# Cross-attention on one NeuronCore: key tiles taken in pairs, with the projections between the two weighings

## The chip, the core and the metric

The kernel runs on one core of a Trainium2 chip. The metric is device time in microseconds (us) of one execution. In the profile PE is TensorE's matmuls, PEld its weight loads, DVE is VectorE, ACT is ScalarE, POOL is GpSimd, and SP is SyncE, whose queue issues the DMAs.

## What is computed

The reference is a chain of residual blocks over `x` of shape (16, 256, 128), with a context `ctx_512` of shape (16, 1601, 64). Two of the blocks hold cross-attention, which is what the change touches. The two have 16 heads each, 256 queries and 1601 keys per batch:

```
q = heads(x @ Wq); k = heads(ctx @ Wk); v = heads(ctx @ Wv)
a = softmax(q @ k.T / sqrt(D))          # 1601 keys
y = concat_heads(a @ v) @ Wo            # then bias and residual
```

D is 8 in the first layer (called c0 here, `small` in the code) and 32 in the second (c1). The rest (self-attention, feed-forward blocks, norms, a quantized feed-forward) is not touched.

## The kernel before

`cross_attention` runs 64 steps in each layer: 16 batches times 4 groups of 4 heads. The 1601 keys are cut into 13 tiles of 128 (the last has 65), and a step has 13 rounds `q` = 0 to 12. All engines walk the same order, written out by hand. A Python loop writes 16 steps (4 batches), which a hardware loop repeats; the last 16 steps are written out again.

What TensorE does in a round, each with the letter that the text uses:

- **S** (`score`, L2476 in c0, L2480 in c1): scores of a key tile against all queries of four heads, into one of two PSUM slots `psS`. It waits until the exponential of the tile two earlier is done, since that frees the slot. Round q scores tile q + 1.
- **M** (`score_maxima`, L2450): two jobs of scores for the *next* step, queries on the partitions, from which DVE takes the row maxima (L2670). Each job takes a slot of the ring `psA`, which has three slots; a job waits for the slot that the third job before it used. Round 9 has two jobs of narrow matmuls. Rounds 10 to 12 work for the step after the next, and in round 10 the first of them waits in c1 until the stacked query and the first piece of the stacked keys of that step have landed (`q_stacked`, `k_stacked[0]`).
- **W** (`weigh`, L2493): exponentials of tile q times the values, four heads side by side, each in 32 columns of the array, summed in `psO` over the 13 tiles. It waits for the exponential of tile q.
- **A** (`add_rows`, L2500, c1 alone): row sums of the exponentials, with four 32-column matmuls as in W. Tiles 9 to 12 have one each, and at round 12 one more takes the sum that POOL has made of tiles 0 to 8.
- **R** (`maxima_rows`, L2464, round 11): puts the finished maxima into rows 96 and 97 of the queries.
- **O** (`output`, L2517): output projection of the batch before, in steps with g = 0 (the first group of a batch).

Projections for later steps or batches stand behind W of their round: **Q** (`query`, L2412), **K** (`keys`, L2424, two halves) and **V** (`values`, L2439, two halves). K and V contract over 64 rows, two chunks side by side in the array. K and V take two ring slots each, Q takes one. In c0 keys and query are made in steps with g = 1 and values in steps with g = 2, for the next batch; in c1 every step makes all of them (keys and query for the step two later, values for the next).

The other engines:

- ACT takes the exponential of each tile (`exp`, L2318), copies the high part of each K and Q job (L2281, L2283) and the values of V (L2308). Its stream is in order: in round q first the exponential of tile q + 1, then the copies.
- DVE takes the maxima, makes the low parts of K and Q (L2645, L2647), which frees their slots, and in steps with g = 0 inverts the sums (`invert`, L2696, at round 2) and spreads them (`spread_sums`, L2703, at rounds 3 and 5).
- POOL in c1 adds the exponentials of tiles 0 to 8 (L2234). An exponential whose buffer (one of four) holds a tile that POOL reads waits for that addition.
- SP, in c1, writes the finished query to DRAM (L2095), reads it back stacked (3 DMAs, L2099), and copies the keys into their stacked form in three pieces of 12 DMAs (L2110). Piece 0 waits until tiles 0 to 3 of the step are scored, piece 1 until tiles 4 to 7 are, and piece 2 until all are. In steps with g = 0 three loads of the context come ahead (L2080 to L2084). In c0 this is done once per batch (`stack_batch`).

The rounds of the projections are constants:

```python
if small:
    Q_AT, KEYS_AT, VALUES_AT, UNIT_STEPS, VALUE_STEPS = 1, (0, 4), (0, 4), (1,), (2,)
else:
    Q_AT, KEYS_AT, VALUES_AT, UNIT_STEPS, VALUE_STEPS = 1, (0, 7), (3, 5), (0, 1, 2, 3), (0, 1, 2, 3)
```

Of the kernel before, what the change touches and what calls it, by code (L numbers as in the profile page):

```python
# [1859 lines left out]
def cross_attention(nc, r, name, w, *, D, kv_src, resid, dest):  # L1860
# [3 lines left out]
    KT = len(kts)  # L1864
# [27 lines left out]


    if small:
        Q_AT, KEYS_AT, VALUES_AT, UNIT_STEPS, VALUE_STEPS = 1, (0, 4), (0, 4), (1,), (2,)
    else:
        Q_AT, KEYS_AT, VALUES_AT, UNIT_STEPS, VALUE_STEPS = 1, (0, 7), (3, 5), (0, 1, 2, 3), (0, 1, 2, 3)
    OUT_AT = 8 if small else 12
    ROWS_AT = 11
    UJ = 5  # L1900
    VJ = len(chunks)
# [53 lines left out]
    with nc.cleanup_on_exit(), ExitStack() as ctx:  # L1955
# [29 lines left out]
        maxima = sb("maxima", [P, QT, HG, 4])  # L1985
# [64 lines left out]
        with nc.Block() as block:  # L2050
            @block.sync
            def _(sp):
# [79 lines left out]
                def step(t, k, last):  # L2132
# [4 lines left out]
                    for q in range(KT):  # L2137
# [19 lines left out]
                        if at.values and q in VALUES_AT:  # L2157
                            ring.take(2)
                        if at.out and q == OUT_AT:
                            ring.take()  # L2160
# [111 lines left out]
            @block.scalar  # L2272
            def _(act):
                ring = Ring(SLOTS, jobs_of_turn + PAD)
                nc.scalar.sem_inc(exped, SR)
                nc.scalar.sem_inc(y_out, 1)

                def high(dst, src, n):

                    if small:  # L2280
                        nc.scalar.activation(dst, src, ACT.Identity, bias=bias[:, n:n + 1]).then_inc(high_made, 1)  # L2281
                    else:
                        nc.scalar.activation(dst, src, ACT.Copy).then_inc(high_made, 1)  # L2283

                def query_high():

                    job = ring.take()
                    act.wait_ge(full[job[0]], filled(job))
                    high(QP[:, 0, :], psA[:, job[0], 0:T], 0)

                def keys_high(half):

                    for c in (2 * half, 2 * half + 1):
                        a, n = chunks[c]
                        job = ring.take()
                        act.wait_ge(full[job[0]], filled(job))
                        high(KP[:, 0, a:a + n], psA[:, job[0], 0:n], 1)

                def values_of(pair, slot):

                    for c in (2 * pair, 2 * pair + 1):
                        kt, end = 4 * c, min(4 * c + 4, KT)
                        n = kts[kt][1]
                        job = ring.take()
                        act.wait_ge(full[job[0]], filled(job))
                        src = psA[0:n, job[0], 0:(end - kt) * P].rearrange("p (k h d) -> p k h d", k=end - kt, d=D)
                        out = V[slot][0:n, kt * HEADS * VC:end * HEADS * VC].rearrange("p (k h c) -> p k h c", k=end - kt, c=VC)
                        nc.scalar.activation(out[:, :, :, 0:D], src, ACT.Copy).then_inc(free[job[0]], 1)  # L2308

                def exp(s, k, kt):  # L2310

                    n = kts[kt][1]
                    i = KT * s + kt
                    act.wait_ge(scored, i + 1)
                    act.wait_ge(pv, i + 1)
                    if (kt - ER) % KT in pooled:
                        act.wait_ge(added, all_added(s, kt - ER))
                    nc.scalar.activation(E[0:n, (k * KT + kt) % ER, :, :], psS[0:n, (k * KT + kt) % SR, :, :],  # L2318
                                         ACT.Exp, scale=scale).then_inc(exped, 1)

                def step(t, k, last):
                    at = At(t, k, last)
                    for q in range(KT):
                        if q < KT - 1:
                            exp(at.s, k, q + 1)
                        elif at.next_step:
                            exp(at.s + 1, k + 1, 0)
                        if q == ROWS_AT and at.next_step:
                            ring.take(ROW_JOBS)
                        ring.take(len(maxima_of(at, q)[1]))  # L2330
                        if at.units and q == KEYS_AT[0]:
                            if small:
                                act.wait_ge(written, WRITES * at.u)
                            else:
                                for piece in range(2):
                                    act.wait_ge(k_stacked[piece][at.before], 16 * K_DMAS * (at.before_fills + 1))
                            keys_high(0)
                        if at.units and q == Q_AT:
                            act.wait_ge(written, WRITES * at.u)
                            query_high()  # L2340
                        if at.units and q == KEYS_AT[1]:
                            if not small:
                                act.wait_ge(k_stacked[2][at.before], 16 * K_DMAS * (at.before_fills + 1))
                            keys_high(1)
                        if at.values and q in VALUES_AT:
                            act.wait_ge(pv, ER + KT * at.s)
                            values_of(VALUES_AT.index(q), at.value_slot)
                        if at.out and q == OUT_AT:
                            out_job = ring.take()
                    act.wait_ge(pv, ER + KT * (at.s + 1))  # L2350
                    if at.out:
                        act.wait_ge(full[out_job[0]], filled(out_job))
                    if small:
                        nc.scalar.activation(Y[:, at.g, :], psO[:, 0, :], ACT.Copy).then_inc(y_out, 1)  # L2354
                    else:
                        if at.g > 0:
                            act.wait_ge(summed, 1 + at.b * SUMS + at.g)
                        nc.scalar.activation(Y[:, at.g:at.g + 2, :], psO[:, :, :], ACT.Copy).then_inc(y_out, 1)

                def body(t, last):  # L2360
                    ring.turn(t)
                    for k in range(1, LAST + (0 if last else 1)):
                        step(t, k, last)
                    if not last:
                        ring.take(PAD)
                        ring.done()

                act.wait_ge(cleared, n_first)
                for u in range(AHEAD):
                    if u > 0:  # L2370
                        for piece in range(2):
                            act.wait_ge(k_stacked[piece][0], 16 * K_DMAS)
                    keys_high(0)
                    if u > 0:
                        act.wait_ge(written, WRITES * u)
                    query_high()
                    if u > 0:
                        act.wait_ge(k_stacked[2][0], 16 * K_DMAS)
                    keys_high(1)
                    if u == 0:  # L2380
                        for pair in range(2):
                            values_of(pair, 0)
                ring.take(NM + ROW_JOBS + EARLY + 1)
                exp(0, 0, 0)
                step(0, 0, False)
                with act.Fori(0, TURNS - 1) as t:
                    body(t, False)
                body(TURNS - 1, True)

            @block.tensor  # L2390
            def _(pe):
# [147 lines left out]
                def step(t, k, last):  # L2539
                    at = At(t, k, last)  # L2540
                    for q in range(KT):
                        if q == ROWS_AT and at.next_step:
                            rows = maxima_rows(at.s + 1)
                        if q < KT - 1:
                            score(at.s, k, *at.unit(0)[0:2], q + 1)
                        elif at.next_step:
                            for job in rows:
                                pe.wait_ge(free[job[0]], emptied(job))
                            score(at.s + 1, k + 1, *at.unit(1)[0:2], 0)
                        maxima(at, q)  # L2550
                        if pooled and q not in pooled and q > 0:
                            tile_sums(at, k, q)
                        if at.out and q == OUT_AT == KT - 1:
                            output(at.b - 1)
                        if pooled and q == KT - 1:
                            pe.wait_ge(added, all_added(at.s, pooled[-1]))
                            add_rows(at.g, sums[:, :, :], P).then_inc(sums_used, 1)
                        weigh(at, k, q)
                        group = 0 if small else (k + 2) % NG
                        kv_slot = at.batch_of_unit % 2  # L2560
                        if at.units and q == KEYS_AT[0]:
# [58 lines left out]
            def _(dve):  # L2620
# [106 lines left out]
                def step(t, k, last):  # L2727
                    at = At(t, k, last)
                    for q in range(KT):
# [15 lines left out]
                        if at.values and q in VALUES_AT:  # L2745
                            ring.take(2)
                        if at.out and q == OUT_AT:
                            output(at.b - 1)
# [773 lines left out]
```

## Time and profile before

| | us |
|---|---|
| median of 3 runs | 6788.2 (6781.35 to 6813.71) |
| the profiled execution | 6774.6, span 6772.9 |
| PE busy over the span | 5281.6 (78%) |
| DVE, ACT, POOL busy | 4062.4, 2685.9, 1840.7 |
| stretch of c0 | about 848 to 2488 |
| stretch of c1 | about 4138 to 6263 |

The span is the time from the first to the last instruction of the profiled execution. A row of the timeline gives the start in us, the duration, the engine, the line, the operation, what is written and read, and the count of instructions merged into the row; in brackets stand the idle time of the engine before it and what ended it. Durations of matmuls are modelled and overlap, so the text works with distances between starts.

### The profile page before, as it was taken

Reading aid. Unit: us, or ns where it says so; the run is one execution under the profiler, and the core shown is the slowest. Engines: PE = TensorE matmul, PEld = TensorE weight load, DVE = VectorE, ACT = ScalarE, POOL = GpSimd, SP = SyncE. Lnnn points to the kernel's source line nnn. Section 1 sums busy time; section 2 is a strip of 40 time slices with the busy share of each in tenths; the row PEclk is TensorE's granted clock in tenths of the full one; section 3 lists DMA queues with packets and bytes.
Section 4 is the critical chain, followed back from the end, with each engine's and each line's share of the span. In section 5 each row is a group of like instructions: output and inputs, shape, how many; then the busy total and the mean of one; then the engine's idle time right before and its main releaser. Section 6 shows DMA issues by size and latency. Waiting matters only on the chain. (4 is left out here: it accounts for less than half of the span.)

```text
span 6772.9 us, 118841 instructions
## 1 busy us (share of the span) xinstructions
PE 5281.6 (78%) x40849; PEld 3232.4 (48%) x40849; DVE 4062.4 (60%) x8634; ACT 2685.9 (40%) x3382; POOL 1840.7 (27%) x1602
## 2 busy tenths in 40 slices
PE   4777499999999977227777647999999999999541
PEld 3555355555555535114555434555555555555311
DVE  4555577777777753644444445666666666665348
ACT  1222155555555542212222223555555555555220
POOL 1000000000000002212222213565565666666100
PEclk9777699999999987557777777999999999999765
DMA  1111121212212200334444204333333334332000
GB/s 35 28 28 28 42 55 39 63 47 47 63 32 62 60 4 0 78 68 93 93 93 102 57 1 98 99 100 94 98 100 97 96 99 101 95 99 68 7 0 12
DMA packets 330669, 420.03 MB, mean 62 GB/s; under 512 B 95432, under 2 KB 213072, under 8 KB 328144
## 3 DMA queue, kind: packets, MB, share of 16 engines
q1 hardware_dynamic: 328912, 407.29, 25.1%
q10 hardware_dynamic: 1280, 6.56, 0.4%
q8 instruction: 278, 4.55, 0.3%
q14 instruction: 199, 1.63, 0.1%
HBM read 160.55 MB, written 95.70 MB: 38 GB/s over the span
## 5 line engine op out<-in xcount | busy, mean ns | idle before, releaser
L2670 DVE TENSOR_REDUCE c_maxima<-c_psA 128x1 f32<-128x512 f32 (+1 forms) x3328 | 2081.2, 665 | 865.8 <-PE c_psA L2450 850.8
L2318 ACT ACTIVATE YT<-c_psS 128x1024 f32<-128x1024 f32 (+1 forms) x1664 | 1703.3, 1024 | 1181.6 <-PE c_psS L2476 650.5
L2450 PE MATMUL c_psA<-c_KS,c_QS 96*128 96x512 f32 (+1 forms) x4096 | 1197.9, 381 | 120.8 <-DVE c_KP L2647 63.0
L2234 POOL TENSOR_TENSOR c_sums<-c_sums,YT 128x1024 f32<-128x1024 f32 x448 | 1061.8, 2370 | 170.7 <-ACT YT L2318 100.8
L2450 PEld LDWEIGHTS c_psA<-c_KS,c_QS 96*128 96x128 f32 x4096 | 692.1, 193 | 329.4 <-DVE c_KP L2647 103.4
L2493 PE MATMUL c_psO<-YT,XO 128*32 128x256 f32 (+1 forms) x9984 | 796.7, 391 | 3.2 <-ACT YT L2318 3.0
L2480 PE MATMUL c_psS<-c_QS,c_KS 98*128 98x256 f32 (+1 forms) x3328 | 625.5, 310 | 7.6 <-issue 7.6
L2476 PE MATMUL c_psS<-c_QS,c_KS 98*128 98x512 f32 (+1 forms) x1664 | 613.2, 450 | 8.2 <-issue 8.2
L2480 PEld LDWEIGHTS c_psS<-c_QS,c_KS 98*128 98x128 f32 (+1 forms) x3328 | 449.6, 187 | 266.4 <-issue 216.6
L2476 PEld LDWEIGHTS c_psS<-c_QS,c_KS 98*128 98x128 f32 (+1 forms) x1664 | 245.7, 186 | 314.0 <-issue 237.8
L2493 PEld LDWEIGHTS c_psO<-YT,XO 128*32 128x32 f32 (+1 forms) x9984 | 223.3, 108 | 360.6 <-issue 281.0
L518 POOL TENSOR_TENSOR a_EM<-a_E,later 128x128 f32<-128x128 f32 x512 | 214.9, 455 | 552.0 <-ACT a_E L612 552.0
L934 DVE TENSOR_REDUCE a_maxima<-a_psA 128x2 f32<-128x512 f32 x256 | 172.1, 689 | 232.0 <-PE a_psA L723 231.4
L2493 PE MATMUL c_psO<-YT,A 128*32 128x256 f32 (+1 forms) x3328 | 271.3, 398 | 0.0
L2647 DVE TENSOR_TENSOR c_KP<-c_psA,c_KP 128x512 fp32r<-128x512 f32 (+1 forms) x256 | 135.3, 571 | 209.1 <-ACT c_KP L2283 209.1
L1436 ACT ACTIVATE a_E<-a_psS 128x1024 f32<-128x1024 f32 (+1 forms) x128 | 103.6, 810 | 370.7 <-PE a_psS L1591 370.7
L2424 PE MATMUL c_psA<-c_kv,c_wk 64*128 64x256 f32 (+1 forms) x1120 | 188.0, 401 | 55.0 <-DMA c_kv<-context_normed 26.2
L2214 POOL TENSOR_TENSOR c_den<-c_den,c_Y 128x256 f32<-128x256 f32 x32 | 23.3, 728 | 742.5 <-ACT c_Y L2354 742.5
L2308 ACT ACTIVATE XO<-c_psA 128x512 f32<-128x512 f32 (+1 forms) x288 | 132.6, 512 | 204.7 <-PE c_psA L2439 204.7
L2439 PE MATMUL c_psA<-c_wv,c_kv 64*128 64x128 f32 (+1 forms) x2080 | 190.5, 292 | 29.4 <-DVE c_maxima L2670 15.1
L2439 PEld LDWEIGHTS c_psA<-c_wv,c_kv 64*128 64x128 f32 (+1 forms) x2080 | 163.3, 190 | 102.3 <-issue 102.3
L612 ACT ACTIVATE a_E<-a_psS 128x1024 f32<-128x1024 f32 x128 | 128.6, 1022 | 184.3 <-PE a_psS L755 183.7
(303 smaller groups left out, 6999.2 us busy)
## 6 DMA issues: line engine op xcount, KB each, us to landing
c_KS<-c_KP SPq DMA_DIRECT2D x1536, 64.0 KB, 2.0
c_KS<-c_KP SPq DMA_DIRECT2D x768, 72.1 KB, 2.1
c_KS<-c_k_parts SPq DMA_DIRECT2D x48, 800.5 KB, 10.8
c_k_parts<-c_KP SPq DMA_DIRECT2D x16, 1601.0 KB, 6.2
a_KS<-a_k_parts SPq DMA_DIRECT2D x48, 512.0 KB, 7.3
a_QS<-a_q_parts SPq DMA_DIRECT2D x48, 512.0 KB, 13.6
c_QS<-c_q_parts SPq DMA_DIRECT2D x192, 128.0 KB, 2.6
c_q_parts<-c_QP SPq DMA_DIRECT2D x80, 256.0 KB, 2.0
```

The source lines that it names most:

```text
L518: ins = nc.gpsimd.tensor_tensor(EM[:, kt, hh, :], E[:, (g * KT + kt) % ER, hh, kt * P:kt * P + P], r.later[:, :], ALU.mult)
L934: nc.vector.tensor_reduce(dst, src, AX.X, ALU.max).then_inc(free[slot], 1)
L2234: nc.gpsimd.tensor_tensor(sums[:, :, :], before, E[:, (k * KT + q) % ER, :, :], ALU.add).then_inc(added, 1)
L2318: nc.scalar.activation(E[0:n, (k * KT + kt) % ER, :, :], psS[0:n, (k * KT + kt) % SR, :, :], ACT.Exp, scale=scale).then_inc(exped, 1)
L2424: ins = mm(psA[:, slot, piece:piece + n], wk[rows, group * P:group * P + P], kv[rows, kv_slot, at:at + n], start=True, stop=True)
L2439: ins = mm(psA[0:n, slot, j * P:j * P + P], kv[rows, kv_slot, at:at + n], wv[rows, group * P:group * P + P], start=True, stop=True)
L2450: ins = mm(psA[:, slot, j * n:j * n + n], QS[0:MAX_AT, slot_q, g if small else 0, hh, qt * P:qt * P + P], KS[0:MAX_AT, slot_k, g if small ...
L2476: ins = mm(out[:, h0:h0 + 2, :], KS[0:MAX_AT + 2, slot_k, k % NG, a:a + n], QS[0:MAX_AT + 2, slot_q, k % NG, h0:h0 + 2, :], start=True, st ...
L2480: ins = mm(out[:, hh, :], KS[0:MAX_AT + 2, slot_k, hh, a:a + n], QS[0:MAX_AT + 2, slot_q, 0, hh, :], start=True, stop=True)
L2493: ins = mm(psO[32 * hh:32 * hh + 32, 0, :], v, E[0:n, (k * KT + kt) % ER, hh, :], start=kt == 0, stop=kt == KT - 1, skip_group_check=True)
L2647: return nc.vector.tensor_tensor(dst, src, of.bitcast(F32), ALU.subtract)
L2670: nc.vector.tensor_reduce(maxima[:, qt, heads[0]:heads[0] + len(heads), c], src, AX.X, ALU.max).then_inc(free[job[0]], 1)
```

## The change

The rounds 0 to 9 are taken as five pairs, (0,1), (2,3), (4,5), (6,7), (8,9). At the first round of a pair TensorE scores two tiles, and ACT takes two exponentials. M of the second round stands behind W instead of ahead of it. The order on TensorE was, for rounds q and q + 1, with a projection behind the first W where there is one:

S(q+1) M(q) W(q) [projection] S(q+2) M(q+1) W(q+1)

and it is now

S(q+1) S(q+2) M(q) W(q) [projection] W(q+1) M(q+1)

The rounds 10 to 12 stay as they were. The projections move to even rounds: Q from round 1 to 2 in both layers, and in c1 the second half of K from 7 to 6 and V from 3 and 5 to 4 and 8.

```diff
     if small:
-        Q_AT, KEYS_AT, VALUES_AT, UNIT_STEPS, VALUE_STEPS = 1, (0, 4), (0, 4), (1,), (2,)
+        Q_AT, KEYS_AT, VALUES_AT, UNIT_STEPS, VALUE_STEPS = 2, (0, 4), (0, 4), (1,), (2,)
     else:
-        Q_AT, KEYS_AT, VALUES_AT, UNIT_STEPS, VALUE_STEPS = 1, (0, 7), (3, 5), (0, 1, 2, 3), (0, 1, 2, 3)
+        Q_AT, KEYS_AT, VALUES_AT, UNIT_STEPS, VALUE_STEPS = 2, (0, 6), (4, 8), (0, 1, 2, 3), (0, 1, 2, 3)
     OUT_AT = 8 if small else 12
+
+
+    PAIRS = (0, 2, 4, 6, 8)
...
                     for q in range(KT):
-                        if q < KT - 1:
+                        if q in PAIRS:
+                            for kt in (q + 1, q + 2):
+                                exp(at.s, k, kt)
+                        elif q < KT - 1 and q - 1 not in PAIRS:
                             exp(at.s, k, q + 1)
-                        elif at.next_step:
+                        elif q == KT - 1 and at.next_step:
                             exp(at.s + 1, k + 1, 0)
...
-                        if q < KT - 1:
+                        if q in PAIRS:
+                            for kt in (q + 1, q + 2):
+                                score(at.s, k, *at.unit(0)[0:2], kt)
+                        elif q < KT - 1 and q - 1 not in PAIRS:
                             score(at.s, k, *at.unit(0)[0:2], q + 1)
-                        elif at.next_step:
+                        elif q == KT - 1 and at.next_step:
                             for job in rows:
                                 pe.wait_ge(free[job[0]], emptied(job))
                             score(at.s + 1, k + 1, *at.unit(1)[0:2], 0)
-                        maxima(at, q)
+                        if q - 1 not in PAIRS:
+                            maxima(at, q)
...
                         weigh(at, k, q)
+                        if q - 1 in PAIRS:
+                            maxima(at, q)
```

## Rows read from the trace of the kernel before

**Rows 1.** Windows of c0, c1: length, busy PE, PEld, DVE, ACT, POOL; clock, DMA, GB/s

```profile
848.00:2488.00 1640.00, 1603.96 (x11703) 844.78 (x11701) 1223.45 (x2179) 935.90 (x1031) 78.20 (x91) 0.99 0.20 48
4138.00:6263.00 2125.00, 2005.44 (x17918) 1221.21 (x17910) 1327.95 (x2410) 1120.30 (x1456) 1298.06 (x620) 0.99 0.38 95
```

**Rows 2.** Timeline of TensorE, one round of c0 without a projection

```profile
999.93 0.64 PE L2493 MATMUL c_psO<-YT,XO 128*32 128x256 f32 x8
1000.50 0.50 PE L2476 MATMUL c_psS<-c_QS,c_KS 98*128 98x512 f32 x1
1000.84 0.40 PE L2476 MATMUL c_psS<-c_QS,c_KS 98*128 98x512 f32 x1
1000.84 0.19 PEld L2450 LDWEIGHTS c_psA<-c_KS,c_QS 96*128 96x128 f32 x1
1001.07 0.39 PE L2450 MATMUL c_psA<-c_KS,c_QS 96*128 96x512 f32 x1
1001.30 0.40 PE L2450 MATMUL c_psA<-c_KS,c_QS 96*128 96x512 f32 x1
1001.63 0.64 PE L2493 MATMUL c_psO<-YT,XO 128*32 128x256 f32 x8
```

**Rows 3.** Timeline of PE in c1: A and W, then K, Q, M after V, M of round 10

```profile
5008.08 0.62 PE L2500 MATMUL c_psO<-c_sums,group_hot 128*32 128x256 f32 x8
5008.52 0.62 PE L2493 MATMUL c_psO<-YT,XO 65*32 65x256 f32 x8
...
5010.19 0.64 PE L2493 MATMUL c_psO<-YT,XO 128*32 128x256 f32 x8
5010.91 1.13 PE L2424 MATMUL c_psA<-c_kv,c_wk 64*128 64x256 f32 x8
5011.97 0.74 PE L2480 MATMUL c_psS<-c_QS,c_KS 98*128 98x256 f32 x4
...
5013.42 0.49 PE L2450 MATMUL c_psA<-c_KS,c_QS 96*128 96x512 f32 x1 [0.48 <-DVE c_KP L2647]
5013.85 0.64 PE L2493 MATMUL c_psO<-YT,XO 128*32 128x256 f32 x8
5014.41 0.70 PE L2412 MATMUL c_psA<-c_xq,c_wq 128*128 128x256 f32 x2
...
5020.06 0.65 PE L2450 MATMUL c_psA<-c_KS,c_QS 96*128 96x512 f32 x2
...
5034.27 0.64 PE L2450 MATMUL c_psA<-c_KS,c_QS 96*128 96x512 f32 x2
```

**Rows 4.** Timeline of ACT in the round of Rows 2: the exponential

```profile
1001.27 1.02 ACT L2318 ACTIVATE YT<-c_psS 128x1024 f32<-128x1024 f32 x1 [0.68 <-PE c_psS L2476]
```

**Rows 5.** Timeline of DVE and PE in c0: maxima; a step with g = 0

```profile
999.80 1.29 DVE L2670 TENSOR_REDUCE c_maxima<-c_psA 128x1 f32<-128x512 f32 x2 [0.41 <-PE c_psA L2450]
...
960.65 1.74 DVE L2696 RECIPROCAL c_rden<-c_den 128x256 f32<-128x256 f32 x1
963.45 0.44 DVE L2703 STREAM_SHUFFLE c_spread<-c_rden 128x256 f32<-128x256 f32 x1
...
962.99 0.50 PE L2450 MATMUL c_psA<-c_KS,c_QS 96*128 96x512 f32 x1 [0.18 <-DVE c_maxima L2670]
```

**Rows 6.** Timeline of the SP queue in one step of c1, and L2110's landing

```profile
5016.08 0.35 SPq L2095 DMA_DIRECT2D c_q_parts<-c_QP  x1
...
5020.75 24.95 SPq L2110 DMA_DIRECT2D c_KS<-c_KP  x36
...
5048.00 0.35 SPq L2095 DMA_DIRECT2D c_q_parts<-c_QP  x1
...
DMA to landing us min/median/max: 1.9/2.0/3.6
```

**Rows 7.** Timeline of POOL in one step of c1, first and last of eight

```profile
5011.25 2.37 POOL L2234 TENSOR_TENSOR c_sums<-YT 128x1024 f32<-128x1024 f32 x1 [0.44 <-ACT YT L2318]
...
5029.76 2.38 POOL L2234 TENSOR_TENSOR c_sums<-c_sums,YT 128x1024 f32<-128x1024 f32 x1 [0.18 <-POOL c_sums L2234]
```

## The prediction

> **What bounds the kernel now.** I read three things in this order: the windows of the two cross-attentions, the timeline of TensorE inside one round, and then, for each engine that the new order could make late, its own timeline.
>
> The windows [rows 1] show PE busy in 1604 of 1640 us of c0 and 2005 of 2125 us of c1; no other engine comes near (DVE 75% and 62%, ACT 57% and 53%, POOL 61% in c1). So TensorE's stream sets the pace, and what counts is the distance from one matmul to the next. The granted clock is 0.99 in both, the 2.4 GHz level almost throughout.
>
> A round of c0 without a projection takes 1.70 us, from W at 999.93 to W at 1001.63 [rows 2]. Its pieces are uneven. Within M, and from the second S matmul into M, the starts are 0.23 to 0.24 apart. From the first S matmul, which follows W, to the second it is 0.34; from the second M matmul into W 0.33. So going from 128-column work to the 32-column work of W costs 0.10 more, and the first weight load after W lies open for another 0.10. Where W follows A, which is 32-column work too, one such block starts 0.44 after the other (5008.08 to 5008.52 [rows 3]; I count 0.45); W followed by S takes 0.57 [rows 2]. Each visit to W thus costs some 0.3 us in entering and leaving.
>
> **A pair without a projection.** Before: two rounds, 3.40. After, with S, S, M, W, W, M: S behind M 0.47 (two spacings of 0.235, as from S into M), S behind S 0.47, M with the step into W 0.56 (1001.07 to 1001.63), W into W 0.45, W with the way out 0.57, M behind W 0.34 + 0.23 = 0.57 and straight on to S. Sum 3.09, **0.31 saved**. S behind M and S behind S are not in the trace; between 0.47 (load hidden, as from S into M) and 0.57 (as behind W) I take 0.47, the rows of the same shape.
>
> How many: c0 has 64 x 5 = 320 pairs. Keys stand in 30 of them, values in 30, the query in 15, O in 15 (15 batches each). That leaves 230: 230 x 0.31 = **71.3 us**.
>
> **A pair with K.** W into K (0.72), then K, are the same in both orders. Before, S followed K at 1.06 and the second M job came 2.51 behind the start of K, because its ring slot was K's and waited for ACT's high part and DVE's low part (5010.91 to 5013.42, idle ended by L2647 [rows 3]); W came 0.43 later. After, W stands where S stood, and is as long; the second M job still waits until 2.51, but then S follows 0.33 behind it instead of W at 0.43. With two S taken without an open load (0.20) that is **0.29**. ACT now has the two exponentials ahead of the copies: with S at 0 the first starts at 0.67 (1001.27 - 1000.50 [rows 2, 4], less the 0.10), and the second ends at 2.7. K starts at 2.2 and its high part began 1.1 later before, at 3.4: the copies are not delayed. c0: 30 x 0.29 = 8.7; c1: 62 steps x 2 = 124, 36.0.
>
> **A pair with V.** No such wait: both M jobs behind V lie in one row of 0.65 (5020.06 [rows 3]). Two open loads (0.20) and one step into W (0.10) go, one load behind W (0.10) comes: **0.20**. c0 30 x 0.20 = 6.0; c1 126 x 0.20 = 25.2.
>
> **A pair with Q or O:** they are 128-column work between two W, so TensorE still goes into W twice. Nothing. The last two steps of c1 have 8 pairs without a projection; there POOL's additions (2.6 a tile, from 5011.25 to 5029.76 in seven steps [rows 7]) are slower than the rounds. Nothing, at most 2.5.
>
> **What becomes late.**
> W(q+1) needs the exponential of its own pair. It ends at 0.67 + 1.02 = 1.69; W(q+1) is wanted at 0.47 + 0.47 + 0.56 + 0.45 = 1.95. Margin 0.26, less the hand-over, of which no row shows ACT to PE alone; a wait would hold M(q+1) and S(q+3) behind it, and DVE with them. From 0 to 0.2 a pair, I take 0 (up to 46 us).
>
> S(q+2) needs the exponential of tile q, the second of the pair before: at 2.7 - 3.1, so done 0.8 ahead.
>
> DVE: two maxima take 1.29 [rows 5], 2.58 in a pair of 3.09, so it still waits. In steps of c0 with g = 0 it also has the reciprocal (1.74) and four shuffles (0.44 each, overlapping) to do ahead of the maxima. Before, that cost TensorE 0.6 (the second M at 962.99 is late, and a little in the next round). Walked through the three slots: the reciprocal runs from 1.25 to 3.0 of pair (2,3), so M(2) is reduced at 3.65 and 4.3, and the second job of M(3), wanted at 2.9, gets its slot at 3.65: 0.8 late. The shuffles make the next two pairs late by 0.6 and 0.25. 1.7 against 0.6, 15 steps: **16.5 us back** (from 0 to 2.5 x 15 = 37). In c1 the projections give DVE time; the same walk gives 1.8 us of waits, about what is there now.
>
> POOL: its eight additions end at 5032.1 [rows 7], 21.2 behind K (5010.91 [rows 3]). The exponential of tile 12 needs the last of them, and that tile is scored a round after the M of round 10, which stands 23.4 behind K now and will stand some 22 behind it. Covered; margin 2.
>
> SP in c1: the query is made one round later, behind two more S, an M and a W: 2.3 us closer to round 10, and the pairs behind it shrink by 0.7 and S(11) by 0.1. The distance from Q to M of round 10 falls from 19.86 (5014.41 to 5034.27 [rows 3]) to about 16.8. That M needs piece 0. In the step shown the write of the query came 1.67 after Q, the 36 key DMAs began at 5020.75 and went out 0.69 apart, so the twelfth about 5028.4; landed 2.0 later, 5030.4, 16.0 after Q [rows 3, 6]. The margin shrinks from 3.9 to 0.8, and landings reach 3.6. I take a wait in some of the 62 steps, 0.16 on average: **10 us back** (from 0 to 1 us each, 62). Pieces 1 and 2 are needed a round or more into the next step. The queue's own cycle is 29.6 of 31.9 (5016.08 to 5045.7; next query 5048.00): a step of 31.0 still holds it.
>
> **Sum.** 6774.6 - 71.3 - 8.7 - 6.0 + 16.5 - 36.0 - 25.2 + 10 = 6653.9 in terms of the profiled execution. It ran 13.6 below the median of the runs. Between 6654 and 6667 I say **6660**.
>
> **A rule against it.** The round of c0 [rows 2] shows a weight load for M beginning at 1000.84, with the second S matmul in flight, and M 0.23 behind it: hidden, though S and M use nearly the same rows. The Trainium skill, TensorE: Matmul & The Clock Gate, Part 3, The mechanism, states that a load overlaps a matmul in flight only where the row groups differ. By that rule S behind S and S behind M would each pay the load; this trace shows otherwise for S into M, and no row shows S into S of two tiles.
>
> **Rivals.**
> 1. *c1 gives nothing* (0.15). The margin of 0.8 to round 10 is wrong by about 1 us, or POOL's or SP's cycle turns out to be the pace of a step. For it: POOL's eight additions take 20.9 of 31.9 us and SP 29.6. Against: both end ahead of what waits for them, as worked out. Then 6660 + 51 = 6711.
> 2. *The second weighing waits for its exponential* (0.07): 0.2 in 230 pairs, 6660 + 46 = 6706. For it: the smallest margin here. Against: ACT waits 0.68 in every round now [rows 4].
> 3. *Loads stay open* (0.05), S behind M or S as behind W. A plain pair saves 0.12 + 0.10 - 0.10 = 0.12, a K pair 0.09, V nothing: 28 + 14 = 42, half the DVE term back: 6788 - 42 + 8 = 6754. Against: the 0.23 from S into M. This is where the rule above would lead.
> 4. *The gain is given back by waits not seen here* (0.05): M behind W shifts both halves of the ring, and each late slot is a late S. 6744 to 6808.
> 5. *Slower* (0.06): M of round 10 waits for piece 0 in all steps of c1. Each us by which the landing comes after M costs 62. It decides against the change once the landing is 0.8 + 130/62 = 2.9 later than worked out, and is beyond 0.5% at 3.5: 6825. For it: Q is later and a late M there holds the maxima of the whole next step. Against: the longest landing is 1.6 over the median, and a later M would itself make the next query later.
>
> **How the numbers follow.** My forecast has 0.62, its own range 6620 to 6695. A measurement of this kernel can tell some 0.5% (34 us) from no change. Faster: 0.62 + 0.15 + 0.07 and half of rival 3, 0.86; same: the other half and rival 4, 0.08; slower 0.06. The range reaches up over rivals 1 and 2 to 6735. Down, it takes in a DVE term of 0, no wait for piece 0, and the clock at full level throughout (1% of 3765 us, 38): 6660 - 16 - 10 - half of 38, about 6610.
>
> **What would show it.** Right: in c0, starts of 0.47 for S behind S, 0.45 for W into W, a plain pair of 3.09; K pairs with the second M still 2.5 behind K; steps of c1 some 0.9 us shorter; ACT's exponentials back to back in twos. Wrong: an idle PE before W, ended by L2318 (rival 2); an M of round 10 ended by c_KS (rivals 1, 5); two S 0.57 apart (rival 3); in steps with g = 0 a wait for c_maxima beyond 2 us.

## The result and the profile after

The changed kernel takes 6606.26 us (median of 4 runs, 6602.38 to 6612.28), the kernel before 6786.1 (4 runs): a ratio of 0.9728, 95% interval 0.9700 to 0.9755. It is faster by 2.7%, and 3.7 us below the low end of the range that I gave. The profiled execution took 6612.28 with a span of 6610.6; the profiled one of before took 6774.6, so the two traces differ by 162.3, the medians by 179.8. Sizes read from single executions are good to some 20 us in this kernel.

Engines in the page after (busy us, share, instructions), then the windows of c0 and c1, columns as in [rows 1]:

```profile
PE 5132.5 (78%) x40849; PEld 3256.4 (49%) x40849; DVE 4050.2 (61%) x8634; ACT 2639.5 (40%) x3382; POOL 1841.4 (28%) x1602
```

```profile
843.00:2412.00 1569.00, 1522.61 (x11718) 882.38 (x11717) 1220.51 (x2187) 907.98 (x1031) 78.45 (x91) 0.99 0.21 50
4059.00:6101.00 2042.00, 1946.49 (x17915) 1210.39 (x17914) 1323.44 (x2409) 1102.11 (x1456) 1298.17 (x620) 0.99 0.39 99
```

PE is still busy almost throughout both windows, and its own busy time fell, by 81 us in c0 and 59 in c1: it stays the engine that sets the pace. I measure a layer from ACT's first to its last copy of a step's result, and a step from one such copy to the next. "Half clock" is the time in which the granted clock of TensorE was 0.5, the 1.2 GHz level:

| us | before | after | change | predicted |
|---|---|---|---|---|
| c0 | 1607.0 | 1535.4 | -71.6 | -69.5 |
| c1 | 2088.7 | 2006.2 | -82.5 | -51.2 |
| outside of both | | | about -8 | 0 |
| step of c1, g = 1, 2, 3 (medians) | 32.02, 31.89, 31.96 | 31.10, 30.91, 31.05 | -0.94 on average | -0.98 |
| step of c1, g = 0 (mean of 15) | 36.86 | 34.28 | -2.58 | -0.98 |
| the same, steps without half clock (median) | 36.01 (8 of 15) | 34.16 (all 15) | -1.85 | |
| half clock in c1 | 47.8 in 11 stretches | 17.1 in 3 | | |

So the surprise sits in c1, in the steps with g = 0.

**The pair itself.** TensorE in a plain pair of c0, against [rows 2]:

```profile
1522.51 1.08 PE L2482 MATMUL c_psS<-c_QS,c_KS 98*128 98x512 f32 x4
1523.43 0.63 PE L2456 MATMUL c_psA<-c_KS,c_QS 96*128 96x512 f32 x2
1523.99 1.07 PE L2499 MATMUL c_psO<-YT,A 128*32 128x256 f32 x16
1525.00 0.73 PE L2456 MATMUL c_psA<-c_KS,c_QS 96*128 96x512 f32 x2
1525.57 1.09 PE L2482 MATMUL c_psS<-c_QS,c_KS 98*128 98x512 f32 x4
```

Two S take 0.92, M with the step into W 0.56, two W 1.01, M behind W 0.57. From S to S that is 3.06 (3.07 in other pairs), where two rounds took 3.36 to 3.40 and I had worked out 3.09. ACT takes its exponentials in twos, as [rows 4] took one, and waits 1.1 ahead of each two:

```profile
1523.17 1.94 ACT L2321 ACTIVATE YT<-c_psS 128x1024 f32<-128x1024 f32 x2 [1.11 <-PE c_psS L2482]
```

**A pair with K, and Q to round 10.** TensorE in c1, against [rows 3]:

```profile
5101.90 1.10 PE L2430 MATMUL c_psA<-c_kv,c_wk 64*128 64x256 f32 x6
...
5103.50 0.49 PE L2456 MATMUL c_psA<-c_KS,c_QS 96*128 96x512 f32 x1
5104.41 0.50 PE L2456 MATMUL c_psA<-c_KS,c_QS 96*128 96x512 f32 x1 [0.42 <-DVE c_KP L2659]
5104.75 1.10 PE L2486 MATMUL c_psS<-c_QS,c_KS 98*128 98x256 f32 x8
...
5131.24 0.70 PE L2418 MATMUL c_psA<-c_xq,c_wq 128*128 128x256 f32 x2
...
5148.32 0.63 PE L2456 MATMUL c_psA<-c_KS,c_QS 96*128 96x512 f32 x2
```

The second M job stands 2.51 behind the start of K, as before, ended by the low part, and S follows 0.34 later. From Q to M of round 10 it is 17.08 (16.8 predicted, 19.86 before), and that M waits for nothing. SP, against [rows 6], and the first and last of POOL's eight additions, against [rows 7]:

```profile
5132.91 0.36 SPq L2098 DMA_DIRECT2D c_q_parts<-c_QP  x1
...
5137.65 24.95 SPq L2113 DMA_DIRECT2D c_KS<-c_KP  x36
5163.89 0.35 SPq L2098 DMA_DIRECT2D c_q_parts<-c_QP  x1
```

```profile
5124.70 2.35 POOL L2237 TENSOR_TENSOR c_sums<-YT 128x1024 f32<-128x1024 f32 x1 [3.96 <-ACT YT L2321]
...
5144.91 2.36 POOL L2237 TENSOR_TENSOR c_sums<-c_sums,YT 128x1024 f32<-128x1024 f32 x1 [0.18 <-POOL c_sums L2237]
```

The query is written 1.67 behind Q as before. The twelfth key DMA goes out at about 5137.65 + 11 x 0.69 = 5145.2 and lands 2.0 later (median), 5147.2: a margin of 1.1 to 5148.32, where I had 0.8. SP's cycle of 30.98 fits a step. POOL is done at 5147.3, 21.6 behind the first K of the step (5125.66) and ahead of who waits for it.

**DVE in a step of c0 with g = 0**, against [rows 5]: DVE, then TensorE:

```profile
1447.67 1.74 DVE L2708 RECIPROCAL c_rden<-c_den 128x256 f32<-128x256 f32 x1
1449.33 1.22 DVE L2682 TENSOR_REDUCE c_maxima<-c_psA 128x1 f32<-128x512 f32 x2
```

```profile
1448.98 0.49 PE L2456 MATMUL c_psA<-c_KS,c_QS 96*128 96x512 f32 x1
1450.01 0.49 PE L2456 MATMUL c_psA<-c_KS,c_QS 96*128 96x512 f32 x1 [0.54 <-DVE c_maxima L2682]
...
1451.89 0.50 PE L2456 MATMUL c_psA<-c_KS,c_QS 96*128 96x512 f32 x1 [0.22 <-DVE c_maxima L2682]
```

The second M job stands 1.03 behind the first instead of 0.23, in the next M 0.62 (from 1451.27): 1.2 of waits, where I had 1.7.

**The step of c1 with g = 0.** TensorE before, then after:

```profile
5080.99 0.39 PE L2450 MATMUL c_psA<-c_KS,c_QS 96*128 96x512 f32 x1
5082.13 0.50 PE L2450 MATMUL c_psA<-c_KS,c_QS 96*128 96x512 f32 x1 [0.75 <-DVE c_maxima L2670]
5082.56 0.64 PE L2493 MATMUL c_psO<-YT,XO 128*32 128x256 f32 x8
5084.10 1.78 PE L2439 MATMUL c_psA<-c_wv,c_kv 64*128 64x128 f32 x16 [0.89 <-DVE c_maxima L2670]
```

```profile
5093.01 0.64 PE L2499 MATMUL c_psO<-YT,XO 128*32 128x256 f32 x8
5093.97 1.09 PE L2456 MATMUL c_psA<-c_KS,c_QS 96*128 96x512 f32 x2 [0.32 <-DVE c_maxima L2682]
...
5096.61 0.64 PE L2499 MATMUL c_psO<-YT,XO 128*32 128x256 f32 x8
5097.46 1.16 PE L2445 MATMUL c_psA<-c_wv,c_kv 64*128 64x128 f32 x16 [0.21 <-DVE c_maxima L2682]
```

Both wait for the maxima that DVE owes behind the reciprocal. Before, V stood at round 3, just behind that debt: it waited 0.89, after 0.75 in front of the M. After, V comes at round 4 and waits 0.21, and the M 0.32. The M's part is not V's doing, as the experiments show. By distances between starts over the whole debt, waits fall from 1.97 to 1.1 a step. The group of V in the costliest lines tells the same over the whole run (busy, mean ns, then idle time and what ended it), before and after:

```profile
L2439 PE MATMUL c_psA<-c_wv,c_kv 64*128 64x128 f32 (+1 forms) x2080 | 190.5, 292 | 29.4 <-DVE c_maxima L2670 15.1 <-DVE c_KP L2645 1.7 <-DVE c_KP L2647 1.5
```

```profile
L2445 PE MATMUL c_psA<-c_wv,c_kv 64*128 64x128 f32 (+1 forms) x2080 | 186.7, 287 | 18.8 <-DVE c_maxima L2682 3.3 <-DVE c_KP L2657 1.7 <-DVE c_KP L2659 1.5
```

A second thing goes with those waits. Windows of 4 us over the same stretches, columns as in [rows 1], before and after:

```profile
5080.00:5084.00 4.00, 2.45 (x22) 1.00 (x15) 4.00 (x9) 1.54 (x2) 3.60 (x3) 1.00 0.41 130
5084.00:5088.00 4.00, 3.90 (x26) 3.03 (x30) 1.06 (x2) 2.02 (x3) 1.74 (x1) 0.57 0.52 134
```

```profile
5091.00:5095.00 4.00, 3.58 (x27) 1.65 (x26) 4.00 (x8) 2.31 (x3) 3.64 (x3) 1.00 0.43 108
5095.00:5099.00 4.00, 3.79 (x43) 2.41 (x41) 3.63 (x11) 2.31 (x3) 3.82 (x2) 1.00 0.39 120
```

Before, PE was busy for 2.45 of 4 us, and the granted clock then fell to 1.2 GHz for 3.41 us (0.57 in the second window: V takes 1.78 there and 1.16 after). After, PE is busy for 3.58 and 3.79, and the clock stays at 2.4 GHz. The waits stood in every step with g = 0 before, but the clock fell in 7 of the 15, each time 10.7 to 11.1 us into the step, close behind V's wait. In the 15 steps after it fell in none.

### The profile page after: what moved, and what is told of

Same layout as the page of the kernel before. It is cut to its first block and busy times, and to the rows that moved or that the text cites. A ratio compares the mean times of both kernels' runs of the same rounds, so it can differ in the third digit from the quotient of the medians.

```text
span 6610.6 us, 118940 instructions
## 1 busy us (share of the span) xinstructions
PE 5132.5 (78%) x40849; PEld 3256.4 (49%) x40849; DVE 4050.2 (61%) x8634; ACT 2639.5 (40%) x3382; POOL 1841.4 (28%) x1602
## 5 line engine op out<-in xcount | busy, mean ns | idle before, releaser
L2321 ACT ACTIVATE YT<-c_psS 128x1024 f32<-128x1024 f32 (+1 forms) x1664 | 1633.5, 1021 | 1301.1 <-PE c_psS L2482 642.4
L2456 PE MATMUL c_psA<-c_KS,c_QS 96*128 96x512 f32 (+1 forms) x4096 | 1253.5, 394 | 118.4 <-DVE c_KP L2659 51.3
L2456 PEld LDWEIGHTS c_psA<-c_KS,c_QS 96*128 96x128 f32 x4096 | 663.2, 192 | 545.8 <-issue 263.4
L2499 PE MATMUL c_psO<-YT,XO 128*32 128x256 f32 (+1 forms) x9984 | 771.2, 389 | 2.2 <-ACT YT L2321 1.8
L2486 PE MATMUL c_psS<-c_QS,c_KS 98*128 98x256 f32 (+1 forms) x3328 | 505.9, 290 | 7.9 <-issue 7.1
L2482 PE MATMUL c_psS<-c_QS,c_KS 98*128 98x512 f32 (+1 forms) x1664 | 496.4, 411 | 6.8 <-issue 6.5
L2486 PEld LDWEIGHTS c_psS<-c_QS,c_KS 98*128 98x128 f32 (+1 forms) x3328 | 443.6, 186 | 85.6 <-issue 42.4
L2482 PEld LDWEIGHTS c_psS<-c_QS,c_KS 98*128 98x128 f32 (+1 forms) x1664 | 288.9, 186 | 117.9 <-issue 41.6
L2499 PE MATMUL c_psO<-YT,A 128*32 128x256 f32 (+1 forms) x3328 | 245.2, 392 | 0.0
L2919 PE MATMUL n_psT<-ident,n_z 128*128 128x128 f32 x96 | 23.6, 428 | 216.5 <-DVE n_z L2835 216.5
```

Source lines behind the costliest of these rows:

```text
L2456: ins = mm(psA[:, slot, j * n:j * n + n], QS[0:MAX_AT, slot_q, g if small else 0, hh, qt * P:qt * P + P], KS[0:MAX_AT, slot_k, g if small ...
L2482: ins = mm(out[:, h0:h0 + 2, :], KS[0:MAX_AT + 2, slot_k, k % NG, a:a + n], QS[0:MAX_AT + 2, slot_q, k % NG, h0:h0 + 2, :], start=True, st ...
L2486: ins = mm(out[:, hh, :], KS[0:MAX_AT + 2, slot_k, hh, a:a + n], QS[0:MAX_AT + 2, slot_q, 0, hh, :], start=True, stop=True)
L2499: ins = mm(psO[32 * hh:32 * hh + 32, 0, :], v, E[0:n, (k * KT + kt) % ER, hh, :], start=kt == 0, stop=kt == KT - 1, skip_group_check=True)
```

## The experiments

Two questions were open: is the gain that of the pairs, as worked out, and where does the rest in c1 come from, the pairs or the places of the projections? The ratios are to the kernel before, timed beside each run (its medians: 6781 to 6791).

**Pairs in one layer alone** (the other with its old order and places).

```diff
-    PAIRS = (0, 2, 4, 6, 8)
+    PAIRS = (0, 2, 4, 6, 8) if small else ()     # c0_pairs, c1 with its old places
+    PAIRS = () if small else (0, 2, 4, 6, 8)     # c1_pairs, c0 with its old Q_AT
```

> The pairs in the first cross-attention (c0) alone; c1 keeps its order and its places. Theory (fewer ways into and out of the 32-column work, fewer open weight loads): c0 gives what the two traces show between its first and last step, some 74 us, so 6710 to 6716 against 6786. Rival (a part of the gain of c1 comes through the clock or the state that c0 leaves): less than the whole minus c1 alone, the two gains do not add up to 180 within 12.

> The pairs in the second cross-attention (c1) alone. The sum of the prediction gave 51 to 61 us: 6725 to 6735. Theory now: the steps with g = 0 give 1.85 us each instead of 0.96, and the stretches at half clock in them go, so 85 to 105 us: 6680 to 6700.

c0 alone: 6721.2, ratio 0.9904 (0.9868 to 0.9939), 65.5 us; c0 takes 1533.1 in the trace, as in the full change. c1 alone: 6682.84, 0.9840 (0.9815 to 0.9865), 103.9 us; c1 takes 2005.1. The two add up to 169 of the 180, and c1 gave twice what the prediction had (51), as forecast here from the trace of the change.

**The places without the pairs, and the pairs without the places.**

```diff
-    PAIRS = (0, 2, 4, 6, 8)
+    PAIRS = ()                                   # places_alone
-        Q_AT, KEYS_AT, VALUES_AT, ... = 2, (0, 6), (4, 8), ...
+        Q_AT, KEYS_AT, VALUES_AT, ... = 1, (0, 7), (3, 5), ...   # pairs_old_places, Q_AT 1 in c0 too
```

> The projections at their new rounds (Q 2, second K half 6, V 4 and 8), no pairs at all. Theory: TensorE goes into and out of W as often as before, so 6786 within 15. Rival (the new places give the extra gain in c1, by spreading ring slots and DVE's work): 20 to 45 us faster, 6740 to 6766, with shorter steps of g = 0.

> The pairs, but the projections at their old rounds: Q 1, second K half 7, V 3 and 5, so behind the second M of a pair instead of between the two W. Theory: the ways into and out of W are as many with V or K behind M (M to V, V to S) as between two W, and one pair fewer is broken up by Q; only ring waits differ: 6580 to 6620. Rival (the place between the two weighings is itself what gives, as W covers the wait for the slots): V and K wait for slots of M, 6640 or more.

The places alone: 6734.15, 0.9923 (0.9899 to 0.9947), 52.6 us faster, with not one pair. c1 falls by 34.6 in the trace: normal steps stay at 31.9, those with g = 0 fall from 36.01 to 34.77 (steps without half clock), and half clock from 47.8 to 20.5 us. That is more than even the rival had. Of the 48.2 us by which the profiled execution is shorter, 34.6 lie in c1 and 10.5 between the two layers, where nothing was changed, so c1's share is the surer size. The profile lists no wait of M's matmuls in c1 for maxima any more, nor one of V's:

```profile
L2445 PE MATMUL c_psA<-c_wv,c_kv 64*128 64x128 f32 (+1 forms) x2080 | 186.8, 287 | 17.8 <-DVE c_KP L2657 1.7 <-DVE c_KP L2659 1.5 <-ACT A L2311 0.7
```

The pairs without the places: 6737.76, 0.9924 (0.9899 to 0.9948). c0 keeps its gain (1537.0), but c1 takes 2133.0, 44 more than before. At odd rounds a projection comes right behind M of its pair and wants ring slots that DVE has not emptied:

```profile
5093.05 0.73 PE L2456 MATMUL c_psA<-c_KS,c_QS 96*128 96x512 f32 x2
5094.42 1.16 PE L2445 MATMUL c_psA<-c_wv,c_kv 64*128 64x128 f32 x16 [0.64 <-DVE c_maxima L2682]
```

V starts 1.37 behind M where it starts 0.71 behind W, and K likewise; V's waits for maxima grow to 93.9 us. K's waits for them, of which the trace of before lists one, come to 40.3. So the places are worth 35 (c1 in the traces) to 53 us (medians) without pairs, and the pairs of c1 are worth something only with them: 103.9 - 52.6 = 51.3 by the medians, 2054.1 - 2005.1 = 49.0 by the traces, about the size that I had forecast for c1.

**V alone moved, in the kernel before.**

```diff
-        Q_AT, KEYS_AT, VALUES_AT, ... = 1, (0, 7), (3, 5), ...
+        Q_AT, KEYS_AT, VALUES_AT, ... = 1, (0, 7), (4, 8), ...   # c1
```

> The kernel before with one constant pair changed: the values of c1 at rounds 4 and 8 instead of 3 and 5. No pairs, query at 1, keys at 0 and 7. Theory (V right behind the round in which DVE is late from the reciprocal is what costs): most of what all new places together gave, 35 to 52 us, 6734 to 6752. Rival (the query's place is what counts, since Q between round 1 and 2 delays DVE's reciprocal and M(2)): less than 15 us.

6720.59, 0.9904 (0.9883 to 0.9925): 60.6 us, within the intervals as much as all the places together. In the trace c1 falls by 33.0, steps with g = 0 to 35.16, half clock to 20.5 us in 3 stretches, none of them in a step with g = 0. V's wait for maxima is 3.3 in all instead of 15.1. Both halves of V moved, but nearly all of the wait was the first half's, at round 3 (0.9 in a step). Normal steps lose 0.17 too, which I did not expect and have not traced.

The rival of this run, the query's place, has a part all the same. M's waits for maxima in c1 (in total, times, longest) are those of before when V moves alone. They are gone when all places move, and some are back with the pairs; before, V alone moved, and the change:

```profile
PE c_psA L2450 <- DVE c_maxima L2670: 11.4, 15, 0.8
PE c_psA L2450 <- DVE c_maxima L2670: 11.3, 15, 0.8
PE c_psA L2456 <- DVE c_maxima L2682: 4.8, 15, 0.3
```

This M stands at round 3, and of what else the places alone moved, only Q stands ahead of it. With Q at round 1, DVE starts the reciprocal behind the query's low part, 2.04 us after the start of M(1)'s maxima (5351.62 - 5349.58 in one step of before). With Q at round 2 it starts 1.20 after them (5314.44 - 5313.24), so the debt begins 0.84 earlier. Steps with g = 0 and without half clock give the shares: 36.01 before, 35.16 with V moved, 34.77 with all places, 34.16 with the pairs too. V gives 0.85, the other places 0.39, and the pairs 0.61 there, not 0.98.

**A shorter reciprocal**, before and after.

```diff
-  nc.vector.reciprocal(rden[:, :], den[:, :]).then_inc(inverted, 1)
+  (nc.vector.reciprocal if small else nc.vector.tensor_copy)(rden[:, :], den[:, :]).then_inc(inverted, 1)
```

> The kernel before, but in c1 the reciprocal of the sums on DVE (1.74 us) is a plain copy; the normalization of c1 is left out by that. Theory (the steps with g = 0 are long because M and V wait for slots that DVE empties late behind the reciprocal, and the clock drops follow those waits): these steps go from 36.0 to 37.4 to about 34.6, half-clock stretches in c1 from 11 to 4 or fewer, 30 to 45 us faster, 6742 to 6757. Rival (the clock drops come from elsewhere in the step): the stretches stay, 15 us or less.

> The changed kernel with the reciprocal of c1 replaced by a copy on DVE (0.93 us instead of 1.74); the normalization of c1 is left out by that. Theory (what is left of waits in steps with g = 0, 1.1 us, stands behind the reciprocal): these steps go from 34.15 to about 33.4, 9 to 14 us faster than the changed kernel, about 6595. Rival (the waits left have other causes): no change, 6606 within 6.

In the kernel before, the copy takes 0.93 instead of 1.74 and the whole 24.5 us less (6756.66, 0.9954, 0.9935 to 0.9973), between the theory and its rival: c1 falls by 18.4, half clock to 30.7 us in 7 stretches, steps with g = 0 to 35.33. M's waits for maxima are gone from the list, but V still waits for them, 16.8 in all. In the changed kernel the medians differ by 8.4 us (6597.82, 0.9713, 0.9681 to 0.9745), which the intervals do not tell from nothing; its steps with g = 0 take 33.49 in the trace instead of 34.16, close to the forecast. So the reciprocal's length is what M paid for, and V paid for its place.

**The weighings apart:** in pairs without a projection M(q+1) goes back ahead of W(q+1).

```diff
-                        if q - 1 not in PAIRS:
+                        if q - 1 not in PAIRS or not projected(at, q - 1):
                             maxima(at, q)
...
-                        if q - 1 in PAIRS:
+                        if q - 1 in PAIRS and projected(at, q - 1):
                             maxima(at, q)
```

> The changed kernel, but in the 230 pairs of c0 (and 8 of c1) that have no projection and no output, M of the second round stands between the two W again: S S M W M W instead of S S M W W M. The two scores stay together. Theory (each visit to the 32-column work costs the way in, the way out and an open weight load, here that of M instead of S): such a pair is back near 3.40, 230 x 0.33 = 76 us slower than the changed kernel, about 6682. Rival (two scores together hide their load and give the larger part): only the step from W into W (0.12) is lost, 28 us, about 6634.

6659.78, 0.9812 (0.9790 to 0.9833): 53.5 us above the changed kernel, between the 76 of the theory and the 28 of the rival. c0 takes 1588.4, 53 of its 72 us gone; c1, where nearly every pair has a projection, 2010.3. A plain pair of c0:

```profile
1527.00 1.09 PE L2486 MATMUL c_psS<-c_QS,c_KS 98*128 98x512 f32 x4
1527.93 0.62 PE L2460 MATMUL c_psA<-c_KS,c_QS 96*128 96x512 f32 x2
1528.49 0.64 PE L2503 MATMUL c_psO<-YT,A 128*32 128x256 f32 x8
1529.06 0.72 PE L2460 MATMUL c_psA<-c_KS,c_QS 96*128 96x512 f32 x2
1529.71 0.64 PE L2503 MATMUL c_psO<-YT,A 128*32 128x256 f32 x8
```

Each W now costs its own way in and out (0.57 from W to M, and the same to S). This pair, which follows an M, takes 3.28 to the next S at 1530.28; pairs that follow a W take 3.39, against 3.40 before. Two scores in a row hide one weight load, but the M behind W now pays one, so in pairs that follow a W nothing of the gain is left without the two weighings in a row. Two weighings without two scores were not run.

**The query late:** is rival 5's wait real?

```diff
-        Q_AT, KEYS_AT, VALUES_AT, ... = 2, (0, 6), (4, 8), ...
+        Q_AT, KEYS_AT, VALUES_AT, ... = 4, (0, 6), (2, 8), ...   # c1
```

> The changed kernel with the query of c1 at round 4 and the first half of the values at round 2. Theory of the prediction's fifth rival (M of round 10 needs the query 16 us ahead, and has 16.6 to 17 now): the distance falls to about 12.5, M of round 10 waits 2.8 to 3.5 us in 62 steps, 6780 to 6820. Rival (the queue has far more margin than worked out): the changed kernel's 6606 within 15.

6884.81, 1.0143 (1.0108 to 1.0178): slower than before, 278.6 above the changed kernel. M of round 10 now waits for piece 0 (TensorE, then windows of 4 us):

```profile
5066.55 0.71 PE L2486 MATMUL c_psS<-c_QS,c_KS 98*128 98x256 f32 x4
5069.85 1.09 PE L2456 MATMUL c_psA<-c_KS,c_QS 96*128 96x512 f32 x2 [2.59 <-DMA c_KS<-c_KP]
```

```profile
5066.00:5070.00 4.00, 1.41 (x12) 1.24 (x12) 1.32 (x5) 1.02 (x1) 0.00 (x0) 0.99 0.42 101
5070.00:5074.00 4.00, 4.00 (x30) 2.20 (x31) 2.01 (x4) 0.00 (x0) 0.00 (x0) 0.58 0.36 86
```

Over c1 these waits come to 138.2 us in 60, and behind nearly each of them the clock falls to 1.2 GHz: 59 stretches, 279.9 us, 262.8 more than in the changed kernel. The run moves V too: its first half, now at round 2, waits 24.1 us for maxima in the 15 steps with g = 0, where the changed kernel's V waits 3.3. In all, the waits of M and V grow by some 150 us (138.2 - 2.7 for piece 0, and 24.1 - 3.3 - 4.8 for maxima). c1 is 270.2 longer in the trace, so an estimated 120 us are left for the clock, a little under half of the 262.8.

**A sixth pair**, (10, 11), in both layers, then in c1 alone.

```diff
-    PAIRS = (0, 2, 4, 6, 8)
+    PAIRS = (0, 2, 4, 6, 8, 10)                                       # sixth_pair
+    PAIRS = (0, 2, 4, 6, 8) if small else (0, 2, 4, 6, 8, 10)         # sixth_pair_c1
```

> The changed kernel with rounds 10 and 11 as a sixth pair (S(11) S(12) M(10) W(10), then R, W(11), M(11)). Theory: another 0.3 in 64 steps of each layer, 35 to 42 us faster than the changed kernel, about 6566. Rival (in c1 the exponential of tile 12 now comes a round earlier and waits for POOL's last addition, which holds W(12) and the next step): c0's 20 us alone, about 6587, with ACT waiting for c_sums in most steps of c1.

> The changed kernel with rounds 10 and 11 as a sixth pair in c1 alone, since in c0 that pair gave nothing (M(11) came right behind R and waited for R's ring slots). Theory: c1's steps 0.2 us shorter, 12 us faster than the changed kernel, 6592 to 6597. Rival (within what the runs scatter): 6600 to 6610.

Both layers: 6600.49, 0.9729 (0.9709 to 0.9749), which the interval does not tell from the change and which is less than either forecast. c1 falls by 11.9 in the trace (0.2 a step), c0 rises by 3.9, since what follows R in the shorter round waits for it:

```profile
1514.46 1.00 PE L2456 MATMUL c_psA<-c_KS,c_QS 96*128 96x512 f32 x2
1515.77 0.74 PE L2482 MATMUL c_psS<-c_QS,c_KS 98*128 98x512 f32 x2 [0.31 <-DVE c_QS L2700]
```

In c1 alone: 6593.29, 0.9708 (0.9684 to 0.9733), c1 1993.6, 12.6 less than in the changed kernel. It is the best version, by the traces; its interval overlaps that of the change (0.9700 to 0.9755), so the times alone do not tell the two apart.

## Why the prediction was right and where it failed

The forecast of faster was right; 6660 was 53.7 too high. Of that, 31.3 is c1, 2.1 c0, some 8 lies outside of both layers (not followed), and 12 is how I set the profiled executions against the medians: I added 6.1 to my sum, and the changed kernel's profiled execution was 6.0 above its median.

**What held.** The price of entering and leaving 32-column work held: a plain pair of 3.06 to 3.07 against 3.09, with the terms one by one. W into W was 0.46 and the way out 0.55 (medians of the 230 pairs; 0.45 and 0.57 forecast); no load stayed open between the two S or ahead of M. Rival 3 is out: S and M use nearly the same rows, and two S with their loads take 0.92, four spacings of 0.23. The Trainium skill (TensorE: Matmul & The Clock Gate, Part 3, The mechanism) says that a load overlaps a matmul in flight only where the row groups differ; the trace does not agree with that here. The weighings apart show that without W into W the gain of a plain pair is lost. The K pair kept the second M at 2.51, and normal steps of c1 lost 0.94 against 0.98. Rival 2 (the second weighing waits for its exponential) is small: W's waits for ACT grow from 30.7 to 42.2 us over the whole run, 27.6 of it in c1. And the wait for piece 0 is nearly absent (waits of c1: in total, times, longest):

```profile
PEld c_psO L2499 <- ACT YT L2321: 27.6, 81, 1.7
PE c_psA L2456 <- DMA c_KS<-c_KP: 2.7, 4, 1.1
```

Rival 1 is out: c1 gave more than forecast. Rival 5's mechanism is real, as the late query shows, and dearer than I priced it, since the clock comes on top; a margin of 1.1 kept it away. Rival 4 shows in small, in c0's rounds 10 to 12 (below).

**What failed.** The step is "In c1 the projections give DVE time; the same walk gives 1.8 us of waits, about what is there now." Nearly 2 us was there before (1.97 a step), but 1.1 is left: the new places take nearly half of it away, and the sum had nothing for that. I priced where the projections go for the queues (SP's margin) and inside a pair, and never asked what their move does in a step with g = 0. V no longer stands right behind the maxima that the reciprocal delays, and Q no longer holds the reciprocal back.

The other part of the miss in these steps is the clock, which the sum left as it was. The mean of these steps fell by 2.58 instead of 0.98, 24 us in 15 steps. Steps without half clock fell by 1.85; with 0.94 for the pairs, as in the other steps, 0.91 is fewer waits (14 us in all, against 13 by the distances). What is left, some 11 us, went with the stretches at half clock, which 7 of the 15 steps had before and none after. V moved alone and the places alone, without pairs, show this by itself (33.0 and 34.6 us of c1).

**Terms that were mis-sized.** The 10 us for piece 0 came to 2.7. The DVE term of c0: 1.2 of waits against 1.7, so 9 us back instead of 16.5; DVE started the maxima at 1449.33, 0.08 ahead of the reciprocal's recorded end (1447.67 + 1.74), and caught up within two pairs. A step of c0 with g = 0 gained 0.49 instead of 0.14. A step with g = 3, all plain pairs, gained 1.27 (22.93 to 21.66) instead of 5 x 0.31. From S(1) on, by medians, its first pair went from 3.38 to 3.17 and the next three from 3.36 to 3.07. The fifth went from 3.72 to 3.41, and rounds 10 to 12 from 5.75 to 5.91. The first pair's S(1) stands behind W(12) of the step before and not behind M, so a load that the sum had hidden stays open; and behind M(9) the rounds 10 to 12 became longer, where I had counted 0.1 less for S(11). Half clock in c0 fell from 23.9 to 13.7 us, which is in the -71.6. So c0's hit within 2.1 us is partly luck, as errors of both signs met. Stretches at half clock in both layers fell together from 71.7 to 30.8 us. If half of that is time, 20 us came from the clock; the sum had nothing for it, and the low end of the range 19.

**Open.** How often the clock falls differs between executions: in the run with pairs in c0 alone, c1's order was that of before, and its profile shows 112.6 us of half clock in c1 against 47.8. So the 11 us of the clock are those of two executions and not a fixed price. That the waits bring the falls is argued from where the falls stand, and from two runs in which one of the two waits goes alone: V's with V moved, M's with the shorter reciprocal. Neither has a fall at that place in a step with g = 0. Nor is it settled why medians moved more than traces in the runs with new places (52.6 to 48.2 for the places alone, 60.6 to 32.3 for V alone), why V alone shortens the normal steps, or why rounds 10 to 12 of c0 became longer.

## What to carry to other kernels

Count how often TensorE goes into and out of column-tiled work, price each visit from distances between starts, and put such visits side by side; what stands between two other blocks gains nothing. When a change also moves work that takes buffers from a shared ring, price the move by itself: look at each place for the consumer that owes the slots, in the steps where that engine is late, not only in the usual step. Ask too what the move puts ahead of that engine's long instruction. And a wait of TensorE is to be priced with the clock that may fall behind it.

## What the runs showed of the hardware

- After a stretch in which PE was busy for 2.45 of 4 us, the granted clock fell to 1.2 GHz for 3.41 us, although the engine was then busy for 3.90 of 4. The same two waits (0.75 and 0.89 us in the step shown) stood in all 15 such steps, and the clock fell in 7. With a wait of 2.3 us on average in nearly every step (the late query) it fell nearly every time, and cost an estimated 120 us beside some 150 us of waits.
- Two S blocks in a row, on the same rows, took 0.92 us with their weight loads, four spacings of 0.23; behind 32-column work the first load cost 0.10 more. One block of 32-column matmuls followed another after 0.44 to 0.46 us, where a lone W followed by S or M took 0.57.
- On DVE a copy of 128 x 256 floats took 0.93 us in the kernel before and 0.70 in the changed one, the reciprocal of the same shape 1.74 in both.
